# Expert rows in blocks of 128 in place of 256, with weight pieces fetched in pairs

**Trace summary.** The page is one execution under the profiler, slowest core; times in us unless marked ns, Lnnn a source line. Parts: engine busy times, 40 slices in busy tenths (PEclk is TensorE's granted clock), DMA queues, the critical chain, the costliest instruction groups (busy, mean ns, idle before and its releaser), DMA issues.

```text
span 2415.1 us, 42632 instructions; the slowest of 8 cores (2385.2 to 2415.1 us)
## 1 busy us (share of the span) xinstructions
PE 2286.7 (95%) x16148; PEld 1425.5 (59%) x16148; DVE 541.0 (22%) x851; ACT 826.5 (34%) x1368; POOL 862.6 (36%) x885
## 2 busy tenths in 40 slices
PE   6999999886999997999999999999999999999997
PEld 3444443333666665666666666666666666666664
DVE  2555665573121110000000000000000000000464
ACT  2566666634232221222222222222222222222222
POOL 4545454662013032333333333333333333331342
PEclk9999999998999999999999999999999999999999
DMA  9988788266602299999911197398951599917763
GB/s 166 134 108 106 104 112 127 62 183 227 202 1 36 52 150 185 178 180 171 197 51 39 47 178 162 71 174 183 177 139 42 106 195 178 202 52 266 257 227 122
DMA packets 110851, 334.95 MB, mean 139 GB/s; under 512 B 51776, under 2 KB 52160, under 8 KB 88640
## 3 DMA queue, kind: packets, MB, share of 16 engines
q0 software_dynamic: 78576, 255.91, 57.4%
q1 hardware_dynamic: 32080, 76.32, 9.7%
HBM read 917.65 MB, written 83.93 MB: 415 GB/s over the span
## 4 chain that ended last, share of the span: by engine, by line
PE 88%; DVE 3%; issue 3%; DMA 2%; another core or an unknown queue 2%; ACT 1%; POOL 1%; SPq 0%; DVEq 0%; POOLq 0%; ACTq 0%
PE pS L1141 35%; PE pP L1123 24%; PE pC L1123 12%; PE pP L959 4%; PE pC L1057 3%; PE pS L1027 3%; PE pM L1061 2%; PE pP L936 2%; PE pP L995 1%; DMA rows<-x 1%; DMA xst<-x 1%; DVE sumS L1383 1%; PE pM L1156 1%; PE pS L1039 1%
## 5 line engine op out<-in xcount | busy, mean ns | idle before, releaser
L1141 PE MATMUL pS<-wsl,hb 128*128 128x512 bf16 x3968 | 892.6, 379 | 18.1 <-DMA wsl<-w2r,iw 15.9
L1123 PE MATMUL pP<-xT,wsl 128*128 128x256 bf16 x5296 | 648.4, 274 | 13.9 <-DMA wsl<-w1r,iw 6.1
L1141 PEld LDWEIGHTS pS<-wsl,hb 128*128 128x128 bf16 x3968 | 387.6, 98 | 442.3 <-issue 21.7
L1123 PEld LDWEIGHTS pP<-xT,wsl 128*128 128x128 bf16 x5296 | 518.0, 98 | 100.0 <-issue 16.8
L1265 ACT ACTIVATE hb<-pP,b1e 128x256 bf16<-128x256 f32 x491 | 233.9, 476 | 649.4 <-PE pP L1123 643.7
L1237 ACT ACTIVATE et<-pS,cst 128x1024 bf16<-128x1024 f32 (+1 forms) x320 | 298.1, 985 | 169.6 <-PE pS L1039 86.5
L1123 PE MATMUL pC<-xT,wsl 128*128 128x256 bf16 x2640 | 344.6, 274 | 6.7 <-DMA wsl<-w1r,iw 5.2
L835 POOL DMA_INDIRECT wsl<-w1r,iw x161 | 159.1, 988 | 378.5 <-PE pP L1123 208.4
L1123 PEld LDWEIGHTS pC<-xT,wsl 128*128 128x128 bf16 x2640 | 258.8, 98 | 50.4 <-issue 7.9
L835 POOL DMA_INDIRECT wsl<-w2r,iw x161 | 159.1, 988 | 338.2 <-PE pS L1141 295.7
L1265 ACT ACTIVATE hb<-pC,b1e 128x256 bf16<-128x256 f32 x245 | 116.7, 476 | 335.4 <-PE pC L1123 333.0
(11 more groups left out here) (164 smaller groups left out, 1341.4 us busy)
## 6 DMA issues: line engine op xcount, KB each, us to landing
wsl<-cvs POOLq DMA_DIRECT2D x32, 1024.0 KB
ysd<-yev SPq DMA_DIRECT2D x46, 512.0 KB
cvs<-w1r POOLq DMA_DIRECT2D x8, 1024.0 KB, 16.0
cvs<-w2r POOLq DMA_DIRECT2D x8, 1024.0 KB, 16.5
cve<-w1r POOLq DMA_DIRECT2D x8, 1024.0 KB, 13.3
cve<-w2r POOLq DMA_DIRECT2D x8, 1024.0 KB, 12.9
rows<-x SPq DMA_DIRECT2D x16, 512.0 KB, 5.9
x2d<-rows SPq DMA_DIRECT2D x16, 512.0 KB, 4.1
```

Of the source, the lines that this page charges most:

```text
L1123: mm = pe.matmul(ring[q % 3][:, 0:256], w[:, c * 1024 + k * 128:c * 1024 + k * 128 + 128], xT[:, k * S + col0:k * S + col0 + 256], start=( ...
L1141: mm = pe.matmul(pS[t][:, nn * 512:nn * 512 + 512], h[:, kc * 256 + t * 128:kc * 256 + t * 128 + 128], w[:, kc * 1024 + nn * 512:kc * 1024 ...
```

**Starting point.**

- median of 3 runs: 2522.44 us (2406.17 to 2674.59)
- the profiled execution: 2416.68 us, its span 2415.1 us
- spans of the cores in it: 2385.2 to 2415.1 us, granted clock 0.988 to 0.991
- TensorE busy: 2286.7 us, 95%
- ScalarE, VectorE, GpSimd busy: 34%, 22%, 36%
- share of TensorE in the chain that ended last: 88%
- software DMA queue: 255.91 MB, 57.4% of the 16 engines
- HBM read and written: 917.65 MB and 83.93 MB

**Reference program.**

```python
logits = relu(xf @ Wr1 + br1) @ Wr2 + br2          # 1024 -> 256 -> 8
tg, ti = top_k(softmax(logits), 2)
tg = softmax(tg / 2)
out = silu(xf @ Ws1 + bs1) @ Ws2 + bs2             # shared, 1024 -> 4096 -> 1024
for e in range(8):
    h = silu(xf @ We1[e] + be1[e]) @ We2[e] + be2[e]
    out = out + sum(tg * (ti == e), -1)[:, None] * h
```

**Modification.** Routed experts get 39 blocks of 128 rows in place of 23 of 256. The number of blocks of an expert is the count of its rows in 128s, and blocks left over go to experts with fewer than three. A block accumulates its 128 rows in one half of PSUM, and the next in the other. The first layer's matmuls of routed experts have 128 columns in place of 256, and SiLU's instructions too. The 16 pieces are stored in DRAM as eight pairs, in the order in which they are used, a row of 8192 values to each partition, and one gather brings a pair, once both its pieces have been used. Two pairs (four pieces) come from the bf16 copy. The shared expert keeps its blocks of 256.

```diff
-NB = 23
+NB = 39
+def tiles_before(n):
+    if n <= KS:
+        return 2 * n
+    if n <= LAST0:
+        return KS + n
+    return 2 * n - NB
-ROWS = NB * 256
+ROWS = NB * 128
+LEAST = 3
-CONV_E = (11, 14)
+PAIR = {p: n // 2 for n, p in enumerate(ORD)}
+CONV_P = (3, 6)
+NCV = len(CONV_P)
...
-    din("w1r", [NE * 1024, 4096])
-    din("w2r", [NE * 1024, 4096])
+    din("wp", [NE * 1024, 8192])
...
-    wsl = [at(f"wsl{k}", [128, 4096], BF16, slot_off(k)) for k in range(16)]
+    wpr = [at(f"wpr{p}", [128, 8192], BF16, slot_off(SLOTS[2 * p])) for p in range(8)]
...
-            if j < 7 and l in (2, 9, 17, 25, 32):
+            if j < 7 and l in (2, 8, 14, 21, 28, 34):
                 convert(1)
...
+        def pair_used(n, p):
+            for kind, i in ORD[2 * p:2 * p + 2]:
                 if kind == 1:
                     pool.wait_ge(h_mm, l1_unit(n, 4 * i + 3) + 1)
                 else:
                     wait_l2(pool, n, i)
...
+        for b in range(NB):
+            n = KS - 1 + b
+            for p in range(8):
+                pair_used(n, p)
+                if p in CONV_P:
+                    gather(wpr[p][:, :], cve, iwc[:, b:b + 1], w_ld[p], CONV_P.index(p) * 128 * 8192,
+                           8 * NCV * 128 - 1)
                 else:
+                    gather(wpr[p][:, :], d["wp"], iw[:, b:b + 1], w_ld[p], p * 128 * 8192, NE * 1024 - 1)
...
-                    pe.wait_ge(y_ev, 4 * n)
+                    pe.wait_ge(y_ev, 2 * tiles_before(n) - (2 if is_expert(n) else 0))
             h = hb[(8 * n + i) % 3]
-            for t in range(2):
+            width = 128 if is_expert(n) else 256
+            for t in range(width // 128):
+                acc = pS[(n - KS) % 2] if is_expert(n) else pS[t]
                 for kc in range(4):
                     for nn in range(2):
-                        mm = pe.matmul(pS[t][:, nn * 512:nn * 512 + 512],
-                                       h[:, kc * 256 + t * 128:kc * 256 + t * 128 + 128],
-                                       w[:, kc * 1024 + nn * 512:kc * 1024 + nn * 512 + 512],
+                        mm = pe.matmul(acc[:, nn * 512:nn * 512 + 512],
+                                       h[:, kc * width + t * 128:kc * width + t * 128 + 128],
+                                       w[:, w0 + kc * 1024 + nn * 512:w0 + kc * 1024 + nn * 512 + 512],
                                        start=(i == 0 and kc == 0), stop=(i == 7 and kc == 3),
                                        skip_group_check=True)
...
-                act.activation(out=hb[(8 * n + i) % 3][:, c * 256:(c + 1) * 256], in_=ring[q % 3][:, 0:256],
+                width = 128 if is_expert(n) else 256
+                act.activation(out=hb[(8 * n + i) % 3][:, c * width:(c + 1) * width], in_=ring[q % 3][:, 0:width],
                                func=AF.Silu, bias=bias[:, 4 * i + c:4 * i + c + 1]).then_inc(h_ev, 1)
```

More of the change, by code:

```diff
@@ L65 @@
     COMB_END.append((COMB_END[-1] if COMB_END else 0) + (3 if _kind == "held" else 2))
-ROWS = NB * 256
+ROWS = NB * 128
 SKIP = 1000000.0
+LEAST = 3
 ORD = ((1, 0), (1, 1), (2, 0), (1, 2), (2, 1), (1, 3), (2, 2), (1, 4),
        (2, 3), (1, 5), (2, 4), (1, 6), (2, 5), (1, 7), (2, 6), (2, 7))
-SLOTS = (5, 6, 7, 8, 9, 10, 11, 12, 13, 14, 15, 3, 0, 1, 2, 4)
-SLOT = {p: SLOTS[n] for n, p in enumerate(ORD)}
-CONV_E = (11, 14)
-CONV_S = tuple(range(16))
-NCV = len(CONV_E)
+SLOTS = (6, 7, 8, 9, 10, 11, 12, 13, 14, 15, 0, 1, 2, 3, 4, 5)
+assert all(SLOTS[2 * p + 1] == SLOTS[2 * p] + 1 for p in range(8))
+PAIR = {p: n // 2 for n, p in enumerate(ORD)}
+CONV_P = (3, 6)
+NCV = len(CONV_P)
 NV = (2, 1, 1, 1, 1, 1, 1, 0)
@@ L228, in build_nc @@
     din("l3m", [128, 8], BF16)
-    din("rtab", [128, 112])
+    din("rtab", [128, 136])
     din("tokid", [128, 16], I32)
     y = nc.dram_tensor("y", [S, D], F32, kind="ExternalOutput").ap()
-    cvs = nc.dram_tensor("cvs", [len(CONV_S) * 128, 4096], BF16).ap()
-    cve = nc.dram_tensor("cve", [8 * NCV * 128, 4096], BF16).ap()
+    cvs = nc.dram_tensor("cvs", [8 * 128, 8192], BF16).ap()
+    cve = nc.dram_tensor("cve", [8 * NCV * 128, 8192], BF16).ap()
     x2d = nc.dram_tensor("x2d", [S, D], F32).ap()
@@ L249, in build_nc @@
     P0 = XT0 + 32768
-    A0 = P0 + 9344
+    A0 = P0 + 9952
     END = 229344
@@ L257, in slot_off @@
         return W0 + 8192 * k
-    wsl = [at(f"wsl{k}", [128, 4096], BF16, slot_off(k)) for k in range(16)]
[L260 to L265, removed]
+    wpr = [at(f"wpr{p}", [128, 8192], BF16, slot_off(SLOTS[2 * p])) for p in range(8)]
+    ropec = at("ropec_s", [128, S], F32, slot_off(2))
+    ropes = at("ropes_s", [128, S], F32, slot_off(3))
+    wv_sb = [at(f"wv{i}", [128, 2048], BF16, slot_off(4) + 4096 * i) for i in range(2)]
+    bvb = at("bvb", [128, D], F32, slot_off(1))
+    bo_b = at("bo_b", [128, D], F32, slot_off(1) + 4096)
+    wqk = [[at(f"wqk{n}{i}", [128, 1024], BF16, slot_off(5) + 2048 * (2 * n + i)) for i in range(2)]
            for n in range(2)]
-    qkr = [[at(f"qkr{n}{i}", [128, S], BF16, slot_off(5 + i) + 4096 * n) for i in range(2)]
+    qkr = [[at(f"qkr{n}{i}", [128, S], BF16, slot_off(6 + i) + 4096 * n) for i in range(2)]
            for n in range(2)]
[L269 to L272, removed]
+    vbuf = at("vbuf", [128, NT * D], BF16, slot_off(8))
+    ctxT = at("ctxT", [128, 8 * S], BF16, slot_off(12))
+    xst = [at(f"xst{i}", [128, D], BF16, slot_off(12) + 2048 * i) for i in range(16)]
+    wo_a = at("wo_a", [128, 4096], BF16, slot_off(0))
     rows = [at(f"rows{i}", [128, D], F32, slot_off(k) + 4096 * h)
-            for i, (k, h) in enumerate(((2, 0), (2, 1), (3, 0), (0, 0), (0, 1), (1, 0), (1, 1)))]
-    x2b = [at(f"x2b{i}", [128, D], BF16, slot_off(4) + 2048 * i) for i in range(4)]
+            for i, (k, h) in enumerate(((4, 0), (4, 1), (1, 0), (2, 0), (2, 1), (3, 0), (3, 1)))]
+    x2b = [at(f"x2b{i}", [128, D], BF16, slot_off(5) + 2048 * i) for i in range(4)]
     xT = at("xT", [128, 8 * S], BF16, XT0)
@@ L292, in build_nc @@
     l3m = keep("l3m_s", 8, BF16)
-    rtab = keep("rtab_s", 112, F32)
+    rtab = keep("rtab_s", 136, F32)
     tokid = keep("tokid_s", 16, I32)
@@ L304, in build_nc @@
     mv = [keep(f"mv{i}", 8, F32) for i in range(4)]
+    ebt = at("ebt", [128, NB * 8], F32, cur[0])
     lg = keep("lg", 128, F32)
@@ L312, in build_nc @@
     sm = keep("sm", 160, F32)
-    nbt = keep("nbt", 64, F32)
+    nbt = keep("nbt", 128, F32)
     nbs = keep("nbs", 24, F32)
@@ L316, in build_nc @@
     dst_i = [keep(f"dst_i{i}", 16, I32) for i in range(2)]
[L317 to L324, removed]
+    tls = keep("tls", NB, I32)
+    zer = keep("zer", NB, I32)
+    ebf = keep("ebf", 4 * 40, F32)
+    iw = keep("iw", 40, I32)
+    iwc = keep("iwc", 40, I32)
+    ib1 = keep("ib1", 40, I32)
+    ib2 = keep("ib2", 40, I32)
     assert cur[0] <= A0, cur[0] - P0
@@ L413, in build_nc @@
     x2b_st = [sem(f"x2b_st{i}") for i in range(4)]
-    w_ld = [sem(f"w_ld{i}") for i in range(16)]
+    w0_ld = [sem(f"w0_ld{i}") for i in range(16)]
+    w_ld = [sem(f"w_ld{p}") for p in range(8)]
     h_mm = sem("h_mm")
@@ L464, in build_nc, with x_unit @@
     X_LG, X_TOT, X_RANK = 2, 3, 4
-    def x_unit(b, t):
-        return 5 + 2 * b + t
+    def x_unit(b):
+        return 5 + b
     kv8 = rtab[:, 0:8]
-    i256 = bass.AP(rtab, 8, [[112, 128], [0, 8], [1, 8]])
-    lt88 = bass.AP(rtab, 16, [[112, 128], [8, 8], [1, 8]])
-    pcol = rtab[:, 104:105]
+    i128 = bass.AP(rtab, 8, [[136, 128], [0, 8], [1, 16]])
+    lt88 = bass.AP(rtab, 24, [[136, 128], [8, 8], [1, 8]])
+    pcol = rtab[:, 127:128]
     def te(t):
@@ L487, in wait_l2 @@
         else:
-            eng.wait_ge(yt_mm, 2 * (n + 1))
+            eng.wait_ge(yt_mm, tiles_before(n + 1))
     blk_cm = nc.Block()
@@ L559, in _ @@
                              allow_slow_non_contiguous=True).then_inc(tls_ld, 16)
-        for T in range(2 * KS, 2 * LAST0):
+        for T in range(2 * KS, tiles_before(LAST0)):
             sp.wait_ge(y_ev, 2 * (T + 1))
@@ L625, in load_wv @@
                            in_=d["wvr"][qd].rearrange("p k c -> p (k c)")).then_inc(wv_ld[qd % 2], 16)
-        conv_seq = [(0, n) for n in CONV_S] + [(e, n) for e in range(1, NE) for n in CONV_E]
+        conv_seq = [(0, n) for n in range(16)] + [(e, 2 * p + h) for e in range(1, NE) for p in CONV_P for h in range(2)]
         n_conv = [0]
@@ L635, in convert @@
                 n_conv[0] += 1
-                kind, i = ORD[n]
-                r0 = e * 1024 + i * 128
-                src = d["w1r"] if kind == 1 else d["w2r"]
+                p, c0 = n // 2, 4096 * (n % 2)
+                r0 = e * 1024 + p * 128
                 if e == 0:
-                    dst, c0 = cvs, CONV_S.index(n) * 128
+                    dst, q0 = cvs, p * 128
                 else:
-                    dst, c0 = cve, ((e - 1) * NCV + CONV_E.index(n)) * 128
-                pool.dma_start(out=dst[c0:c0 + 128, :], in_=src[r0:r0 + 128, :]).then_inc(cvs_done if e == 0 else cve_done, 16)
```

(121 more changed lines are left out.)

61 lines of the change are left out of this document (30 added, 31 removed).

**Estimate beforehand.** TensorE was taken to bound the expert phase. Eight changes x 105 us and 24 blocks x 29.5 us make 1548 us against 1397 before; 150 added to 2407 to 2417 gives about 2550 us, between 2440 and 2630.

**Outcome.** Slower: a run takes 9.7% more time than it did.

The changed kernel takes 2643.85 us (median of 4 runs, 2623.16 to 2765.28), the one before 2464.31 us (median of 4, 2401.62 to 2674.59). These medians include executions in which one die (cores 0 to 3 or 4 to 7) ran at a lower clock; with those left out it is 2623.16 to 2652.71 us against 2401.62 and 2406.17 us, a ratio of 1.097 with a 95% interval of 1.0821 to 1.1118. The change makes the kernel about 10% slower.

A forecast was written before the change was run, and what follows sets the result against it.

The forecast's parts named there:

- A block of 128 rows takes 29.5 us: Expert phase, TensorE: 256 x 56 ns + 64 x 220 ns + one transpose group, given as 29.5 us a block.
- The price of a 128-column matmul: First expert layer: 56 ns apiece, from eight transposes taking 0.61 us, 0.22 us of it the latency of one.
- 105 us for each change of expert, in which two blocks are done: Expert stage: 97 us of weight load, plus 8 us for freeing the first pair and using the last.
- The whole stage takes 1548 us: Expert stage after the change: eight changes x 105 us and the other 24 blocks x 29.5 us.
- The same stretch before: Expert stage before the change: 24 blocks x 58.2 us = 1397 us.
- TensorE waits some 45 us at each expert: Expert stage: after the change TensorE waits some 45 us for DMA at each expert.
- Pair packets are worth nothing, two more converted pieces 6 us a load: Expert weight load: larger packets valued at nothing, as rates go by bytes read; two more converted pieces save about 6 us.
- So 150 us are added to 2407 to 2417 us: Whole kernel: the expert stage's growth from 1397 to 1548 us added to the time before, giving about 2550 us.

**Why the prediction was wrong in its size, though right in its cause.**

**The main cause of the measured outcome is the exposed weight load.** An expert's weights are held once, so its load runs only from the last block of the expert before to the end of its own first block. With 256 rows those two blocks take 113 us and nearly hide a load, which keeps DMA busy for about 100 us; with 128 rows they take 58 us. On the slowest core of the changed kernel seven of the eight first blocks of an expert took 73 to 83 us where a plain one takes 28.8, and in one followed closely TensorE waited 42 of 79 us for gathers. With seven of eight loads left out, the stage of the expert blocks took 1200 to 1204 us on cores 0 to 3 in place of 1551 to 1575; with all pieces read from a bf16 copy, 43% fewer bytes, it took 1233 to 1257 us over all cores in place of 1522 to 1575. The arithmetic saved, 170 to 180 us, is real, and the exposed loads take it twice over.

The steps of the prediction:

- *A block of 128 rows takes 29.5 us.* It took 28.6 us on cores 4 to 7 and 28.8 on cores 0 to 3 (medians). The terms named, 256 x 56 ns + 64 x 220 ns + 0.61 us, add up to 29.0 us and not to 29.5. The price of a 128-column matmul, read as 56 ns from a group of transposes, held. The Trainium skill (TensorE: Matmul & The Clock Gate, "Wait — 56ns, not 53.3ns?") gives 55.6 ns for 128 columns and 215.7 ns for 512 at the higher clock; an estimate from them, for the 256 and 64 matmuls of a block, is 28.0 us, and the trace agrees, with 28.6 us for a plain block that holds 0.6 us of transposes besides.
- *105 us for each change of expert, in which two blocks are done: 97 for the load and 8 for freeing the first pair and using the last.* At the change followed closely it was 29 + 79 = 108 us. In these, DMA was busy for 99 us, some 13 of them for other transfers, so the load alone had 86 us and not 97, and 9 us passed without DMA: the total was met by errors that offset each other. On core 1 the first change took 63 + 57 = 120 us, as the block ahead of the first expert is a shared one of 256 rows, and six more took 102 to 110 us. At the eighth the expert before had a single block, so the block ahead was a first block itself.
- *The whole stage takes 1548 us.* It took 1522 to 1575 us over the eight cores, with 1546 us halfway between the median cores (1540 and 1551). On core 1 it was 120 us for the first change, seven first blocks of 77.7 us on average (forecast: 75.5) and 31 other blocks of 29.1 (29.5). The same stretch before, forecast at 1397 us, took 1372 to 1392.
- *TensorE waits some 45 us at each expert.* 281 us for f32 gathers over eight changes is 35 us on average; on core 1 TensorE waited 23 us for weights at the first change and 35 to 47 us at the other seven.
- *Pair packets are worth nothing, two more converted pieces 6 us a load.* Together they changed nothing: with blocks of 128 and single pieces, four cores took 1551 to 1574 us for the stage, with pairs 1551 to 1575. Taken apart, converting two pieces fewer with pairs kept made the stage 24 to 39 us longer on two cores, 3 to 5 us a load. The rest makes it likely that pairs cost about as much; that was not measured by itself.
- ***So 150 us are added to 2407 to 2417 us* is the step that failed.** It took the time outside the expert stage as unchanged. (The sum it names is 2557 to 2567 us, and was given as 2550.) It had no term for the 16 more conversions, though the diff raises their number. Ten of them fall in attention. They kept DMA full from 450 to 500 us (share 0.99 in place of 0.39), the loads of x landed 14.0 us after issue in place of 5.9, and the feed-forward part began at 618 to 623 us in place of 587 to 594. With only two pieces converted and all else as in the changed kernel, it began at 587 and 591 us on the two cores that can be read. With pairs and four converted pieces alone, and blocks of 256, the kernel took 2439.93 us, a ratio of 1.0104 (1.0075 to 1.0134): about 25 us of the missing time, measured by itself. With the 25 us, or the 26 to 36 us of the later start, the sum would have been 2582 to 2603 us; measured were 2623 to 2653, and what is left lies in how the cores differ.
- That is the second fault of the same step: it compared with the core that was slowest before (1392 us in the stage), but the slowest core after is another. Core 1 went from 1372 to 1565 us, 193 us, where core 5 went from 1392 to 1523, 131 us; the forecast 150 lies between. Core 1's whole difference is 36 (attention) + 30 (blocks 0 to 3) + 193 (expert stage) + 7 (tail) = 266 us; core 5's is 27 - 2 + 131 + 0 = 156 us. The metric takes the worst core, so an increase that varies by core costs more than its mean. Core 1 is the slowest in the two other executions as well (2633.3 and 2621.5 us).

The 30 us in blocks 0 to 3 stand on cores 0 and 1 of this execution alone, and are not counted as a cost of the change. The granted clock of these cores was 0.81 for 160 us, from 778 us on, while TensorE worked without a pause:

```profile
820.00:880.00 60.00, 60.00 (x348) 37.53 (x346) 4.94 (x6) 13.77 (x29) 1.92 (x2) 0.81 0.12 36
```

At 0.81, 160 us hold 130 us of work, so that is 30 us lost, 7 of them in block 4 (an estimate from these figures); on core 1 a wait of 7.6 us for a SiLU comes on top. On cores 2 to 7 the same blocks take 247 to 251 us, and in the other two executions core 0 takes 2585.9 and 2595.7 us in place of 2635.5. What sets it off is open.

The lower clock inside the expert stage is a follower, not a cause: over the last block of one expert the granted clock was 1.00, over the first of the next, in which TensorE stood waiting for weights, 0.76, and over the block behind it 1.00 again. The Trainium skill (TensorE: Matmul & The Clock Gate, "What's actually happening") says that the throttled state is the default and activity releases it; the trace agrees, with those three figures. With the loads shortened or left out the granted clock of whole cores was 0.973 to 0.979 in place of 0.918 to 0.934.

**What to carry to other kernels.**

Before a loop body is halved, ask what each transfer hides behind: a single-buffered load that just fits behind two blocks of 56.5 us is exposed by some 50 us once they take 29 us each, and here some 175 us of saved arithmetic brought 350 us and more of exposed loads. The Trainium skill (Trainium Kernel Development and Optimization, "Best Practices") advises double-buffering to overlap DMA with compute; no run here has a second set of weights, of which one takes 128 KB of each partition. Where there is no room for a second, a bf16 source is what shortens a load, and the conversions that pay for it must find a stage whose DMA has slack: here those of two more pieces took 24 to 39 us off the expert stage and ended attention 26 to 36 us later. And price every stage that the diff touches, not only the one that it is about, on the core that will be slowest afterwards.

**What the runs showed of the hardware that was not expected.**

In two kernels with 39 short blocks, ScalarE was late on cores 4 to 7 and not on cores 0 to 3. With single pieces (16 gathers to a block, most with indices out of bounds) plain blocks took 31 to 38 us in place of 28.6 on cores 4 to 7, and in three executions those cores are the longer ones (2622 to 2729 us against 2570 to 2610 us). With one load only, core 7 had 29 to 31 us for most blocks and 62 us of waits for SiLU. The trace (core 5 of the kernel with single pieces, 1240 to 1360 us) puts ScalarE's pauses down like this:

```profile
ACT hb L1279 <- PE pP L1133: 38.8, 29, 4.8
ACT hb L1279 <- PE pC L1133: 23.8, 18, 5.8
...
ACT hb L1279 <- remote: 19.2, 8, 4.2
```

Both kernels ran on the same chip, on which all cores of the kernel before took 2381 to 2415 us. What reached ScalarE late, and why on these cores alone, was not tried and stays open.
